# GNN edge kernel: three sorted chunks of 216, 80 and 36 tiles go through units instead of two of 192 and 96, and the unit stage is written out straight

**Profile.** How to read it: one execution, slowest core, us unless ns; L and a number is a source line. 1 busy time by engine, 2 the same in 40 slices (tenths; PEclk the granted TensorE clock), 3 DMA queues, 4 the chain that set the end, 5 groups by cost and what they waited for, 6 DMA issues and landing times.

```text
span 1726.2 us, 49950 instructions
## 1 busy us (share of the span) xinstructions
PE 1293.1 (75%) x12484; PEld 1123.9 (65%) x12485; DVE 1294.0 (75%) x6296; ACT 805.1 (47%) x2701; POOL 1245.8 (72%) x1304
## 2 busy tenths in 40 slices
PE   6747877776776677587878777778877887788884
PEld 6735554555555555486777777777776777777773
DVE  7889998888888888475667776777766676677775
ACT  4643332222222222365555555555555555565554
POOL 4277777777777777777777777777777777777772
PEclk9979898888988888899889999998999899998987
DMA  6675555555555555666666666666666666666663
GB/s 170 198 214 158 149 158 151 151 147 152 153 148 152 147 153 149 176 200 181 183 183 186 184 185 192 189 185 186 185 183 183 183 195 190 184 184 186 184 185 91
DMA packets 224139, 298.21 MB, mean 173 GB/s; under 512 B 47110, under 2 KB 169946, under 8 KB 223806
## 3 DMA queue, kind: packets, MB, share of 16 engines
q0 software_dynamic: 61440, 167.85, 34.4%
q1 hardware_dynamic: 161568, 128.76, 26.3%
q10 hardware_dynamic: 992, 0.33, 0.1%
HBM read 280.48 MB, written 15.64 MB: 172 GB/s over the span
## 4 chain that ended last, share of the span: by engine, by line
POOL 57%; issue 22%; DVE 8%; DMA 5%; PE 4%; POOLq 1%; ACT 1%; DVEq 1%; SPq 0%; ACTq 0%
POOL region L904 57%; DMA region<-node_table,idx_stage 3%; DMA idx_stage<-src_idx 1%; PE psum L560 1%; DVE relu_dot L545 1%; PE psum L535 1%; DVE psum L540 1%; DVE parts L577 0%; POOLq L901 0%; PE psum L1183 0%; DVE stats L1433 0%; DMA b_table<-parts 0%; DVE parts L576 0%; PE psum L1175 0%; DVEq L1576 0%
## 5 line engine op out<-in xcount | busy, mean ns | idle before, releaser
L904 POOL DMA_INDIRECT region<-node_table,idx_stage x1280 | 1226.3, 958 | 421.5 <-issue 413.3
L550 ACT ACTIVATE weight<-score,be_bc 128x4 f32<-128x4 f32 x321 | 95.5, 297 | 725.9 <-DVE relu_dot L545 714.3
L560 PE MATMUL psum<-weighted,region 128*128 128x128 f32 x2576 | 410.4, 309 | 1.6 <-ACT weighted L554 1.6
L535 PE MATMUL psum<-b_window,onehotT 128*128 128x128 bf16 x3840 | 304.4, 236 | 139.7 <-DVE onehotT L519 138.8
L554 ACT ACTIVATE weighted<-psum,weight 128x128 f32<-128x128 bf16 x1284 | 366.0, 368 | 16.6
L560 PEld LDWEIGHTS psum<-weighted,region 128*128 128x128 f32 x2576 | 364.1, 218 | 1.7 <-ACT weighted L554 1.7
L535 PEld LDWEIGHTS psum<-b_window,onehotT 128*128 128x128 bf16 x3840 | 254.3, 106 | 158.4 <-DVE onehotT L519 155.5
L545 DVE SCALAR_TENSOR_TENSOR relu_dot<-psum,we_bc 128x128 bf16<-128x128 f32 x1284 | 296.6, 287 | 65.6 <-issue 46.3
L540 DVE TENSOR_TENSOR psum<-psum,region 128x512 f32<-128x512 f32 x321 | 222.2, 692 | 142.1 <-SPq L748 140.6
L523 PE MATMUL psum<-ident_bf,onehotT 128*128 128x128 bf16 x1284 | 132.8, 229 | 103.1 <-ACT weighted L554 101.1
L590 PE MATMUL psum<-parts 128*128 128x256 bf16 x1176 | 196.1, 276 | 13.4 <-DVE parts L1675 11.4
(11 more groups left out here) (192 smaller groups left out, 1531.3 us busy)
## 6 DMA issues: line engine op xcount, KB each, us to landing
node_bc<-node_rows SPq DMA_DIRECT2D x323, 128.0 KB
b_window<-b_table SPq DMA_DIRECT2D x323, 96.0 KB
parts<-slot_rows SPq DMA_DIRECT2D x50, 512.0 KB
region<-node_table,idx_stage POOLq DMA_INDIRECT x1280
parts<-node_table SPq DMA_DIRECT2D x50, 128.0 KB
b_table<-parts SPq DMA_DIRECT2D x7, 672.0 KB, 5.8
node_table<-h_all SPq DMA_DIRECT2D x7, 448.0 KB, 3.4
node_table<-aggrT SPq DMA_DIRECT2D x7, 448.0 KB, 3.0
```

Source lines behind the costliest of these rows:

```text
L535: last = eng.matmul(ps_z[i][:, t, :], onehotT[:, i, t, :], b_window[:, window, k, :], start=(k == 0), stop=(k == 2))
L560: last = eng.matmul(ps_sum, ring[:, slot * TILES + t, D:2 * D], weighted[:, i, t, :], start=(t == 0), stop=(t == TILES - 1))
L904: pool.indirect_dma_start(out=ring[:, k * TILES + t, :], out_offset=None, in_=table[:, :], in_offset=bass.IndirectOffsetOnAxis(ap=idx_stag ...
```

**Old kernel.**

| what | value |
|---|---|
| median of 3 runs | 1728.93 us (1725.23 to 1731.74) |
| profiled execution, its own time | 1728.02 us |
| span of its profile | 1726.2 us |
| PE, PEld, DVE, ACT busy | 1293.1, 1123.9, 1294.0, 805.1 us |
| POOL busy | 1245.8 us (72%) |
| mean granted TensorE clock | 0.898 |
| chain that ended last | POOL 57%, issue 22%, DVE 8%, DMA 5%, PE 4% |
| instruction queue q14 | 123 packets, 1.01 MB |

**Task.**

```python
h = relu(ln(x @ W1 + b1, g1, bt1))
row, col = src, dst
h_src = h[row]
ef = concatenate([h_src, h[col]], axis=1)
edge_weights = sigmoid(relu(ef @ We1 + be1) @ We2 + be2)[:, 0]
aggr = segment_sum(edge_weights[:, None] * h_src, col, num_segments=n)
gate = sigmoid(concatenate([h, aggr], axis=-1) @ Wg + bg)
h_new = gate * aggr + (1.0 - gate) * h
x = layernorm(x + ln(h_new, g2, bt2))
```

**Change tried.** The chunks become three, of 216, 80 and 36 tiles, with 5, 2 and 1 slot tiles a block; a unit still has 8 slot tiles and four half units, and there are still 49 units. So 83 groups are not gathered and 309 are. The sort takes 17 rounds (11, 4 and 2). The unit stage has 165 groups for 192 half units, so 27 of the groups carry two. A pair of node blocks is normed in 7 groups instead of 8. On PE, DVE, ACT and SP the unit stage is no loop any more: its 165 groups are written out one after the other with constant waits. On POOL the loop stays. The diff, cut:

```diff
-    CHUNKS = 2
-    CAPS = (5, 3)
-    TILES_OF = (192, 96)
+    CHUNKS = 3
+    CAPS = (5, 2, 1)
+    TILES_OF = (216, 80, 36)
     BATCH = 10
     FILL = 5
     ROUND_TILES = 2 * BATCH
     RANK_ROUNDS = tuple(-(-n // ROUND_TILES) for n in TILES_OF)
-    FIRST_ROUND = (0, RANK_ROUNDS[0])
+    FIRST_ROUND = tuple(sum(RANK_ROUNDS[:c]) for c in range(CHUNKS))
     SORT_ROUNDS = sum(RANK_ROUNDS)
     COLUMN_OF = tuple(r * ROUND_TILES for r in FIRST_ROUND)
     COLUMNS = SORT_ROUNDS * ROUND_TILES
     BATCHES = 2 * SORT_ROUNDS
-    TILE_OF = (0, TILES_OF[0])
+    TILE_OF = tuple(sum(TILES_OF[:c]) for c in range(CHUNKS))
...
-    PART_UNITS = UNITS // 2
-    PART_TILES = tuple(PART_UNITS * cap for cap in CAPS)
+    PARTS_OF = (2, 1, 1)
+    PART_TILES = tuple(n // parts for n, parts in zip(SLOT_TILES, PARTS_OF))
+    PART_AT = tuple(2 * sum(PARTS_OF[:c]) for c in range(CHUNKS))
     EDGE_GROUPS = GROUPS - CHUNK_GROUPS
-    UNIT_ROUNDS = (BLOCKS - 1) // 2
+    FIRST_UNIT_GROUP = (SORT_ROUNDS + 1) * SLOTS
+    UNIT_GROUPS = EDGE_GROUPS - FIRST_UNIT_GROUP
+    DOUBLE_GROUPS = HALVES * (BLOCKS - 1) - UNIT_GROUPS
     BLOCK_COUNTS = CHUNKS * BLOCKS
     PAIR_BLOCK = 4
-    PAIR_FIRST = 3
-    PAIRS = UNIT_ROUNDS - PAIR_FIRST
+    PAIRS = 21
+    PAIR_GROUPS = 7
+    FIRST_PAIR_GROUP = EDGE_GROUPS - PAIRS * PAIR_GROUPS
...
+        SLOT_AT = (7 * BANK, 5 * BANK, 5 * BANK + 2 * SLOT_TILES[1])
+        ps_slots = [psum[:, at:at + 2 * n] for at, n in zip(SLOT_AT, SLOT_TILES)]
+        ps_slot_banks = [psum[:, 7 * BANK:7 * BANK + 2 * SLOT_TILES[0]], psum[:, 5 * BANK:5 * BANK + 2 * (SLOT_TILES[1] + SLOT_TILES[2])]]
+        ps_slotsT = [psum[:, at:at + 2 * parts * P].rearrange("c (i n) -> c i n", n=P) for at, parts in zip((7 * BANK, 5 * BANK, 5 * BANK + 2 * P), PARTS_OF)]
...
+        def absolute(g):
+
+            return g + LEAD
+
+        def unit_groups():
+
+            g = FIRST_UNIT_GROUP
+            for u in range(1, BLOCKS):
+                doubled = u * DOUBLE_GROUPS // (BLOCKS - 1) - (u - 1) * DOUBLE_GROUPS // (BLOCKS - 1)
+                for m in range(doubled, HALVES):
+                    yield g, HALVES * u + m, doubled and m == 1
+                    g += 1
+
+        def pair_stage(g):
+
+            if g < FIRST_PAIR_GROUP:
+                return 0, -1
+            return divmod(g - FIRST_PAIR_GROUP, PAIR_GROUPS)
...
-            for first, rounds, tail in PARTS:
-                with sp.Fori(0, rounds) as r:
-                    at = counts(sp, r, UNIT_ROUND + first)
-                    unit = units_at(sp, r, 2, 2, 4, 1, first)
-                    rows_of = units_at(sp, r, 4, 4, 8, 1, first)
-                    for k in range(SLOTS):
-                        j = k // 4
-                        if k % 4 == 0:
-                            sp.wait_ge(onehot_row_set, rows_of(2 * (j + 2)))
-                            load_slots(r * 2 + (2 * first + j + 2))
-                            sp.wait_ge(block_rest_set, unit(j + 2))
-                            load_block(r * 2 + (2 * first + j + 2))
-                        regular(r, UNIT_ROUND + first, k, at)
-                    if tail:
-                        store_pair(r, sp.snap(r + 1, min_val=1, max_val=PAIRS))
+            for g, s, doubled in unit_groups():
+                u = s // HALVES
+                if doubled or s % HALVES == 0:
+                    sp.wait_ge(onehot_row_set, 2 * (u + 1))
+                    load_slots(u + 1)
+                    sp.wait_ge(block_rest_set, u + 1)
+                    load_block(u + 1)
+                regular(g // SLOTS, 0, g % SLOTS, counts_of(g // SLOTS))
+                p, stage = pair_stage(g)
+                if stage == 6:
+                    store_pair(p, p + 1)
...
+            for g, s, doubled in unit_groups():
+                p, stage = pair_stage(g)
+
+                def unit_part():
+                    if doubled:
+                        h_out(s - 2)
+                    h_out(s - 1)
+                    if stage == 2:
+                        pair_gates(p + 1)
+                    if stage == 6:
+                        norm_pair(p + 1, 16 * (p + 1))
+
+                regular(g, absolute, unit_part)
+                next_block(s)
+            h_out(HALVES * BLOCKS - 1)
+            weigh_group(absolute, EDGE_GROUPS - 1)
...
-                if onehots:
-                    pe.wait_ge(unit_weighted, onehots[1](onehots[0] + 1))
                 transpose_onehotT(pe, (k - 1) % 2).then_inc(onehot_psum, 1)
                 if onehots:
-                    transpose_unit(pe, onehots[2], onehots[0] % HALVES).then_inc(unit_onehot_psum, 1)
+                    onehots()
...
+            def gather(s):
+                u = s // HALVES
+                pe.wait_ge(block_lo_set, u + 1)
+                pe.wait_ge(onehot_row_set, 2 * (u + 1))
+                pe.wait_ge(unit_scored, s + 1)
+                pe.wait_ge(h_edge_set, s + 1)
+                gather_unit(pe, u % 2, s % HALVES).then_inc(unit_psum, 1)
+
+            def onehots_of(s):
+                pe.wait_ge(unit_weighted, s + 2)
+                transpose_unit(pe, s // HALVES % 2, s % HALVES).then_inc(unit_onehot_psum, 1)
+
+            def sum_half(s):
+                pe.wait_ge(unit_weighted, s + 3)
+                pe.wait_ge(h_edge_set, s + 3)
+                sum_unit(pe, s % HALVES).then_inc(unit_summed, 1)
 
             pe.wait_ge(weighted_set, counts_of(SPREAD)(SLOTS - 2))
-            for m in range(HALVES):
-                gather(m, 0, count, count, count)
-                if m:
-                    pe.wait_ge(unit_weighted, m)
-                    transpose_unit(pe, 0, m - 1).then_inc(unit_onehot_psum, 1)
-                    sum_half(m - 1, count)
+            for s in range(HALVES):
+                gather(s)
+                if s:
+                    onehots_of(s - 1)
+                    sum_half(s - 1)
...
+            for g, s, doubled in unit_groups():
+                p, stage = pair_stage(g)
+
+                def unit_part():
+                    if doubled:
+                        pe.wait_ge(weighted_set, absolute(g - 2))
+                        onehots_of(s - 2)
+                        gather(s - 1)
+                        sum_half(s - 2)
+                    gather(s)
+
+                regular(g // SLOTS, 0, g % SLOTS, counts_of(g // SLOTS), windows_of(g // SLOTS), unit_part, lambda: onehots_of(s - 1))
+                sum_half(s - 1)
+                if stage == 0:
+                    pe.wait_ge(aggr_set, absolute(g - 4))
+                    gate_pair(p, p + 1)
+                if stage == 2:
+                    transpose_pair(p + 1)
...
-            def score_group(at, k, group):
+            def score_group(at, k, group, mid=None):
                 dve.wait_ge(groups_ready, at(k))
                 dve.wait_ge(z_psum, at(k))
                 add_a(dve, k % 2, k % SLOTS).then_inc(z_added, 1)
                 first = first_node(group)
+                if mid:
+                    mid()
                 dve.wait_ge(z_added, at(k))
                 score_edges(dve, k % 2).then_inc(score_set, 1)
...
-            def regular(r, base, k, at, loaded, between=None):
+            def regular(r, base, k, at, loaded, between=None, mid=None):
                 dve.wait_ge(onehot_psum, at(k - 2))
                 dve.wait_ge(b_loaded[k % WINDOWS], loaded[k // WINDOWS])
                 nodes_onehotT(dve, k % 2, k % WINDOWS).then_inc(onehotT_set, 1)
-                first = score_group(at, k - 1, group_at(r, base, k - 2))
+                first = score_group(at, k - 1, group_at(r, base, k - 2), mid)
...
+            def next_unit(s):
+                u = s // HALVES + 1
+                if s % HALVES == 1:
+                    dve.wait_ge(slot_bc_in, 16 * (u + 1))
+                    dve.wait_ge(unit_psum, HALVES * (u - 1) + 1)
+                    slots_onehot(u % 2, 0)
+                if s % HALVES == 2:
+                    slots_onehot(u % 2, 1)
+                    dve.wait_ge(block_hi_set, u + 1)
+                    rest_of_block(u % 2)
+                if s % HALVES == 3:
+                    dve.wait_ge(block_mid_set, u + 1)
+                    low_of_block(u % 2)
+
+            def score_half(s):
+                dve.wait_ge(unit_psum, s + 1)
+                score_unit(dve, s % 2).then_inc(unit_scored, 1)
+
+            for s in range(HALVES):
+                next_unit(s)
+                score_half(s)
...
+            for g, s, doubled in unit_groups():
...
+                def unit_part():
+                    next_unit(s)
+                    score_half(s)
+                    if stage == 0:
+                        outer_stats(step)
+                    if stage == 2:
+                        gated_pair(p, p + 1)
+                    if stage == 3:
+                        mix_pair(p, p + 1, step)
+                    if stage == 4:
+                        newton_pair(0, step)
+                    if stage == 5:
```

(212 more changed lines are left out.)

34 lines of the change are left out of this document (16 added, 18 removed).

**Forecast.** GpSimd's issue of the indirect gathers was taken to bound the kernel from 77 us to the end: 1728.9 - 55.6 = 1673.3 us, plus a few us for drain and late slots, gives 1676 us, between 1667 and 1702 us.

**Outcome.** Run time went down by 2.8%.

The changed kernel takes 1679.53 us (median of 4 runs, 1678.46 to 1680.01) beside 1728.31 us for the kernel before: 48.8 us less, a ratio of 0.9716 with a 95% interval of 0.9697 to 0.9736.

A forecast was written before the change was run, and what follows sets the result against it.

The forecast's parts named there:

- 44 gathers fewer on GpSimd: Whole kernel: GpSimd's issue of indirect gathers is the bound; 11 groups fewer at 1.265 us a gather save 55.6 us.
- The other engines keep up in the unit stage: Unit stage: with the denser groups PE needs about 4.3 and DVE 4.0 us a group, under POOL's 5.04 us.
- The rival: Unit stage: straight code or the double group's chain passes POOL's pace, 5.5 us a group, 1749 us; chance of slower 0.05.
- Straight code only returns slack: VectorE, unit stage: issue idle of 66.2 and 40.9 us looks like loop turns, which straight code removes, adding to DVE's slack.
- a longer drain and some late slots: Allowance for the drain and late ring slots: a few us added to 1673.3 us, giving 1676 us.
- the ring of 8 slots takes up what a double group is late: Unit stage: a double group is late by some 3 us, which the ring of 8 slots absorbs.

**Why the prediction was right, and which term was too small.**

**The main cause: 44 gathers fewer on GpSimd.** The step said that GpSimd's issue of the indirect gathers, one every 1.265 us, bounds the kernel from the first gather to the last, and that 44 fewer are worth 44 x 1.265 = 55.6 us. That held. The last gather of the changed kernel starts at 1635.9 us instead of 1694.6 us, 58.7 us sooner, at 1.263 us each, and the kernel takes 48.8 us less. Beside a kernel with the same straight code and the two old chunks the last gather starts 53.7 us sooner. With 38 gathers put back (18 in the sort stage, 20 in the unit stage) the last gather moved out by 44.6 us and the kernel by 41.6 us, to 1721.1 us. The pace was 1.261 to 1.265 us in every variant that kept all gathers: the 3.1 us by which 58.7 exceeds 55.6 are this scatter, and a start 1.2 us sooner. (The split of the pace was read a little off: the mean gather is 0.958 us and the gap about 0.3 us; 0.946 us is the median.) The Trainium skill (GPSIMD Engine Reference, section When to use GPSIMD) says that a DMA issued through this engine has its descriptors generated by a pair of its Q7 cores; by that, fewer gathers help and a less busy DMA queue does not. The trace agrees: the pace was 1.256 us a gather at a DMA share of 0.55 and 1.261 us at 0.64 before the change, and 300 / 238 = 1.261 us at 0.67 after it.

**The other engines keep up in the unit stage: right, with little to spare.** The estimate was 4.3 us a group on PE and 4.0 us on DVE against POOL's 5.04 us. Measured busy time per group at POOL's pace is 252.28 / 300 x 5.04 = 4.2 us on PE and 224.43 / 300 x 5.04 = 3.8 us on DVE. But busy time isn't all that they need: with half of the unit stage's gathers left out the other engines took 4.76 us a group, waits on one another included, and that with less load on the DMA. In the changed kernel VectorE waited for gathered rows for only 6.9 us in some 147 groups, so the margin was nearly used up, where the sum of busy times suggested 0.7 us a group. With the late load of the slot rows repaired (below) it waited 95.5 us for them, 0.65 us a group. POOL waited for a ring slot for 7.3 us in the whole run, so it was never held up. The rival was a unit stage at 5.5 us a group, which gave 1749 us; it did not come, as the changed kernel takes 5.08 us a group.

**Straight code only returns slack: right, as far as it was tested.** The reading was that two rows of issue idle on VectorE, 66.2 and 40.9 us and 18 times each, were the turns of the loop. With the two old chunks and the unit stage written out straight those rows are gone, VectorE waits 148.2 us for gathered rows in that stretch instead of 59.5 us and 41.5 us for slot rows instead of 21.6 us, and the kernel takes 1727.0 us beside 1726.6 us, a ratio of 1.0005 (0.9995 to 1.0014). So straight code by itself brought none of the gain. The Trainium skill (Runtime: NRT & Kernel Launch, section Instruction fetch mechanics) says that a taken branch out of the two pages at hand makes the engine fetch the target page before it goes on. By that the idle should come once a loop turn and go with the loop: the trace agrees, 18 times in 780 us, or in some 19 turns of 8 groups of 5.04 us, and gone in the straight code. It doesn't show that the fetch is the cause. Each turn has two idle places, 3.3 us apart (3.71 us before the operation at 1216.50 us and 2.25 us before that at 1219.83 us), and the straight code dropped the register arithmetic of the loop as well. Whether the changed kernel would have kept up with its loops was not tried.

**The drain: the term that was too small.** The sum allowed 2.7 us for "a longer drain and some late slots", and claimed that the ring of 8 slots takes up what a double group is late. The drain behind the last gather grew by 10.3 us, from 31.6 to 41.9 us (by 9.2 us beside the straight kernel with the old chunks), 7.6 us more than allowed. That the kernel came out only 3.5 us over the 1676 us is in part luck: the last gather was 3.1 us sooner than the sum had it, by scatter. What was missed is not the work of the second half unit but a load: in a unit with a double group the broadcast of the slot rows is issued and used in the same group, and 4.7 to 6.6 us pass from its issue to its use. VectorE waited for it 144.9 us in all, beside 34.5 us before; 117.7 us of that fall on the 27 units with a double group. In mid-stage the ring of slots hides this: the consumers ran at most 12.8 us behind POOL from 905 us on, the ring holds some 40 us, and POOL doesn't wait. But what they are behind at the last gather is paid in full, and the last unit has a double group: VectorE waited 4.97 us for slot rows up to 1633.9 us, 2 us before the last gather started. The program loads rows for one unit more than there are node blocks (50 beside 49), so the rows of this last wait are used by no half unit. What the kernel takes without that load was not tried. With a second buffer for the slot rows, loaded one unit earlier, that wait is gone, the drain is 32.1 us and the kernel takes 1672.5 us. In the changed kernel the last gathered rows are added 1646.9 - 1635.9 = 11.0 us after the last gather starts, with the second buffer 1643.5 - 1638.3 = 5.2 us after; the other 4.0 us of the 9.8 are in the work behind that add, and what exactly shortens them was not taken apart.

**What to carry to other kernels.**

Where one engine issues at a fixed pace from start to end, a change is worth the number of instructions that it takes off that engine times the pace, as long as the others keep up; straightening the code of the others or adding to their work shows in their waits, and at the end in the drain. A buffer between the producer and its consumers hides late consumers in mid-stage but not at the end: read the drain behind the producer's last instruction, and VectorE's wait for the producer's data, before trusting it. When two steps are folded into one, look at each load that was issued in the first and used in the second.

**What was not expected of the hardware.**

With half of the unit stage's gathers left out, PE was busy for 254.93 us and DVE for 233.07 us of the 300 us from 1000 us on, so no engine was above 0.85, and yet a group took 4.76 us. From 840 to 1560 us ScalarE waited 97.3 us for TensorE's one-hots and VectorE 104.5 us for the slot rows: no engine was full, so waits between the engines held that pace. Which of them, no run took apart. The turn of a loop was dear as well: in the unit stage of the kernel before it left VectorE idle for up to 4.4 us at one line and up to 3.0 us at another, where a group takes 5 us. In the sort stage, from 190 to 520 us, where the loops also turn every 8 groups, the first of these lines had 0.4 us of such idle in all and the second none.
